# The causal attention stage of a decoder layer moves into the block of the feed-forward stage before it, and is ordered by token tile

## The chip, the cores and the metric

One Trainium2 chip, all 8 cores, no exchange between them. Two cores share one sequence of the batch of four; each reads the whole sequence (256 tokens) and writes half of its tokens. The metric is the device time of the slowest core, in microseconds (us).

## The reference, cut to what matters

Two decoder layers with a layer norm after every part. Before the change's place lies layer 0 (a causal attention with decay, a graph term with a top-76 mask, a ternary feed-forward part with Hadamard rotations); behind it lie a cross attention to a context and a mixture of 8 experts. The change concerns the causal attention of layer 1 and the preparation of the context for the cross attention:

```python
K_latent = X @ WKc_w.T                 # 64 wide
V_latent = X @ WVc_w.T
K = K_latent @ WKu_w.T
V = V_latent @ WVu_w.T
Q = X @ WQ_w.T + WQ_b                  # 16 heads of 16
scores = where(causal, Q K^T / sqrt(16), -1e9)
out = softmax(scores) V
out = out @ WO_w.T + WO_b
x = layernorm(x + out)
x = layernorm(x + cross_attention(x, ctx_512, ctx_512))
```

## The kernel before, in words

The 256 tokens of a sequence are two tiles of 128 (`TPS = 2`), index 0 and 1, also called the first and the second token tile. `M.X[:, i, :]` holds tile i, a token to a partition. From the causal stage on a core computes only its own tokens, 64 of each tile, 128 rows in all; keys and values are needed of all 256.

Every engine has its own written-out list of instructions; semaphores tie the lists. The lists are cut into blocks, and all engines meet at the end of a block. There are three blocks: `layer0` (ends with the two writes of `M.X` at L164), `causal`, and `cross_and_experts`.

`causal` runs so. TensorE (L1145) transposes both token tiles, and (L1149) picks out the own tokens by a multiplication with a selection matrix in `CST`. L1155 makes the latents, L1160 the queries (8 products), L1165 and L1168 the keys of the four head groups and the values. ScalarE adds the query bias in four instructions (L1274) and VectorE the constant row of the keys (L1338, two). The scores are computed twice, for two pairs of head groups: `first_pass` with queries as rows, where a mask is first written to the bank by a product with the identity (L1174), then the scores (L1179); VectorE takes the maxima (`maxima(pair, two)`, L1345); TensorE transposes them (L1194); VectorE adds them to the queries (`with_maxima`, L1353); then `second_pass` (L1203 mask, L1210 scores) with keys as rows, exponentials on ScalarE (L1284), `weigh` (L1223), `turn_sums`, `normalise`, `turn_back`, the product with WO (L1253, L1263), which is added to the own rows of X (L1247), the bias (L1378), and the norm. VectorE's order is `maxima(0,0)`, `maxima(0,1)`, `maxima(1,0)`, `with_maxima(0)`, `maxima(1,1)`, `with_maxima(1)`.

Into this stage the preparation of the cross attention is woven: VectorE splits the context into three bf16 parts (`split`, L176 to L182, tiles CS and CR), TensorE transposes them (L1258), ScalarE copies them to KX (L1301), GpSimd clears CS, QS, KX, VX and fills VX.

In the feed-forward stage TensorE has filler products on a tile WARM (`keep_clock`, L495). GpSimd takes a part of the Hadamard butterflies there (L776, L881) and writes the second token tile of X that the residual needs (L859).

Of the kernel before, what the change touches and what calls it, by code (L numbers as in the profile page):

```python
# [16 lines left out]
P = 128  # L17
# [36 lines left out]
C_SEL = C_KB + 1  # L54
C_OWN = C_SEL + HALF
C_MKQ = C_OWN + TPS * P
# [19 lines left out]
def shape_constants(half):  # L76
# [5 lines left out]
    sel = (np.arange(P)[:, None] == own[None, :]).astype(np.float32)  # L82
    place = np.zeros((P, TPS, P), np.float32)
    for t in range(TPS):
        place[:, t, t * HALF:(t + 1) * HALF] = sel
    mkq = np.where(np.arange(P)[:, None] > own[None, :], NEG, 0.0)
    token = np.concatenate([t * P + own for t in range(TPS)])
    mqk = np.where(np.arange(S)[None, :] > token[:, None], NEG, 0.0)
# [7 lines left out]
        p % 32 == DA, sel,  # L96
        place.reshape(P, TPS * P), mkq, np.zeros((P, HALF)), mkq, mqk], 1).astype(np.float32)
# [88 lines left out]
def build_decoder(nc, inp, out):  # L186
    ctx = ExitStack()
    with ctx:
# [34 lines left out]
        M.BQ = sb("BQ", [P, HA // G0])  # L223
# [14 lines left out]
        layer0(M)  # L238
        causal(M)
# [6 lines left out]
def layer0(M):  # L246
# [7 lines left out]
    with ExitStack() as local:  # L254
# [64 lines left out]
        r2, q2T = [r2_0, r2_1], [q2T_0, q2T_1]  # L319
        block = local.enter_context(nc.Block())  # L320
# [34 lines left out]
        def _(pe):  # L355
# [268 lines left out]
            keep_clock(4, 3)  # L624
            turn_hidden_rounded(1)
            down(0)
            down(1)

        @block.scalar
        def _(act):  # L630
# [135 lines left out]
            act.preload_act_table(ACT.Exp)  # L766

# [19 lines left out]
        def _(pool):  # L787
# [14 lines left out]
            nc.gpsimd.memset(GAM[:, 5:6], -1.0).then_inc(made, 1)  # L802
            pool.wait_ge(ld_near, 16)
# [84 lines left out]
            last_difference(1)  # L888
            normalised(1)
            for a in range(TPS):  # L890
                norm_root(M, pool, t, [a], M.stats, 2 * TPS + a + 1, M.rooted)

        @block.vector
        def _(dve):
# [165 lines left out]
            def normalised(a):  # L1060
                norm_apply(M, dve, Z[a], M.X[:, a:a + 1, :], [a], M.rooted, 2 * TPS + a + 1)
# [45 lines left out]
            normalised(1)  # L1107

def causal(M):
    nc = M.nc
# [3 lines left out]
    with ExitStack() as local:  # L1116
        def sb(name, shape, dt=F32):
            return local.enter_context(nc.sbuf_tensor("c_" + name, shape, dt))

        XT = sb("XT", [P, CH, S])  # L1120
        XQ = sb("XQ", [P, CH, P])
        LAT = sb("LAT", [P, S])
        QT = sb("QT", [P, NG, P])
        KT = sb("KT", [P, NG, S])
        VM = sb("VM", [P, TPS, HA, HEAD])
        NMX = sb("NMX", [P, NG, G0, HEAD])
        PR = sb("PR", [P, 2, G0, 2, QCOLS])
        CN = sb("CN", [P, 2, 2, P])
        RD = sb("RD", [P, 2, 2 * G0])
        NT = sb("NT", [P, D])  # L1130
# [632 lines left out]
```

## Time and profile before

| | us |
|---|---|
| median of 3 runs | 144.02 (143.98 to 152.3) |
| the profiled execution, its time | 144.28 |
| its span on core 1, the slowest with core 6 | 142.6 |
| spans of the eight cores | 138.7 to 142.6 |
| TensorE busy on core 1 | 114.5 (80%) |
| VectorE, ScalarE, GpSimd busy | 91.7, 68.1, 43.2 |

The profiled execution takes 1.7 us more than its longest span (what lies before the first and behind the last instruction), and 0.26 us more than the median. Times in the rows are counted from the first instruction of the core that is named.

### The profile page before, as it was taken

How to read it: one execution, taken by the hardware profiler on the slowest of the kernel's cores; microseconds unless marked ns; L12 is line 12 of the kernel's file. 1: busy time of each engine (PE TensorE's matmuls, PEld its weight loads, DVE VectorE, ACT ScalarE, POOL GpSimd, SP SyncE). 2: the span in 40 equal slices, each digit the busy share in tenths (PEclk: the TensorE clock that was granted, in tenths of full speed). 3: DMA queues.
4: the chain of work that ended last, by engine and by line, in shares of the span. 5: the costliest groups of instructions: out<-in, count | busy, mean ns of one | idle time of the engine just before them, and what ended most of it. 6: DMA issues, size and time to landing. Idle time of an engine off the chain costs nothing. (4 is left out here: it accounts for less than half of the span.)

```text
span 142.6 us, 2623 instructions; the slowest of 8 cores (138.7 to 142.6 us)
## 1 busy us (share of the span) xinstructions
PE 114.5 (80%) x990; PEld 72.4 (51%) x990; DVE 91.7 (64%) x246; ACT 68.1 (48%) x111; POOL 43.2 (30%) x81
## 2 busy tenths in 40 slices
PE   6999989997759789964699979840979977899960
PEld 2454354684514379842687546620745433544640
DVE  0038999987778999998272591347797651526631
ACT  3068899997574436663114006260436675032310
POOL 6046897224847347003770000003000000150002
PEclk9999999999999999999659999999569999999996
DMA  3999999899300000000000000000000000000001
GB/s 90 222 303 321 297 347 307 255 362 308 131 0 0 0 7 0 0 0 0 0 7 0 0 0 5 0 5 0 0 0 0 5 0 0 0 5 0 0 0 37
DMA packets 3180, 10.74 MB, mean 75 GB/s; under 512 B 608, under 2 KB 1120, under 8 KB 2528
## 3 DMA queue, kind: packets, MB, share of 16 engines
q1 hardware_dynamic: 3168, 10.57, 23.8%
q8 instruction: 8, 0.13, 0.4%
q14 instruction: 4, 0.03, 0.1%
HBM read 10.44 MB, written 0.13 MB: 74 GB/s over the span
## 5 line engine op out<-in xcount | busy, mean ns | idle before, releaser
L157 POOL TENSOR_SCALAR RS<-AG 128x1 f32<-128x1 f32 x7 | 3.7, 527 | 75.8 <-DVE AG L147 75.8
L664 ACT ACTIVATE PR<-PS,NEAR 128x1024 f32<-128x1024 f32 x12 | 12.9, 1122 | 0.9 <-PE PS L401 0.9
L1634 DVE TENSOR_REDUCE x_NM<-PS 128x4 f32<-128x1024 f32 x8 | 9.7, 1222 | 2.9 <-PE PS L1453 2.7
L1577 ACT ACTIVATE x_PR<-PS 128x512 f32<-128x512 f32 x16 | 8.6, 597 | 2.3 <-PE PS L1466 2.0
L825 POOL TENSOR_SCALAR_AFFINE_SELECT PR<-PR 128x1024 f32<-128x1024 f32 x8 | 8.6, 1096 | 0.6 <-ACT PR L664 0.6
L1444 PE MATMUL PS<-IDB,QS 128*128 128x128 bf16 x32 | 4.1, 278 | 5.2 <-DVE QS L178 5.2
L401 PE MATMUL PS<-QM,QK 32*128 32x512 f32 x48 | 6.8, 639 | 1.3 <-ACT PR L664 1.2
L1284 ACT ACTIVATE c_PR<-PS 128x768 f32<-128x768 f32 x4 | 3.0, 808 | 8.7 <-PE PS L1210 8.7
L1544 PE MATMUL PS<-GU,x_XT 128*128 128x512 f32 x16 | 7.1, 597 | 0.0
L1453 PE MATMUL PS<-KX,x_Q 128*128 128x256 bf16 x32 | 6.6, 346 | 0.3 <-ACT x_Q L1569 0.3
L928 DVE MAX8 M<-TK 128x8 f32<-128x256 f32 x18 | 6.7, 412 | 0.0
L1466 PE MATMUL PS<-x_Q,KX 128*128 128x512 bf16 x16 | 5.1, 383 | 1.8 <-ACT x_Q L1585 0.7
L421 PE MATMUL PS<-PR,VM 128*32 128x128 f32 x192 | 6.5, 276 | 0.0
L421 PEld LDWEIGHTS PS<-PR,VM 128*32 128x32 f32 x192 | 4.9, 110 | 3.1 <-issue 1.6
L932 DVE MATCH_REPLACE8 TK<-M,TK 128x256 f32<-128x256 f32 x16 | 6.4, 408 | 0.0
L1444 PEld LDWEIGHTS PS<-IDB,QS 128*128 128x128 bf16 x32 | 3.2, 128 | 6.1 <-DVE QS L178 5.6
L900 DVE TENSOR_SCALAR QM<-QK,NEAR 128x512 f32<-128x512 f32 x2 | 1.3, 700 | 7.6 <-ACT QK L634 7.6
L495 PE MATMUL PS<-WARM 128*128 128x512 bf16 x21 | 6.0, 379 | 0.0
L1345 DVE TENSOR_REDUCE c_NMX<-PS 128x4 f32<-128x1024 f32 x4 | 4.7, 1219 | 1.5 <-PE PS L1179 1.5
L359 PE MATMUL PS<-WARM 128*128 128x512 bf16 x10 | 4.4, 631 | 1.2 <-DVE WARM L896 1.2
L1569 ACT COPY x_Q<-PS 128x512 bf16<-128x512 bf16 x4 | 2.2, 588 | 6.4 <-PE PS L1444 6.4
L1475 PE MATMUL PS<-x_PR,VX 128*32 128x128 f32 x128 | 5.2, 279 | 0.1
(278 smaller groups left out, 291.2 us busy)
## 6 DMA issues: line engine op xcount, KB each, us to landing
GU<-in_GU SPq DMA_DIRECT2D x1, 2048.0 KB, 15.7
RAW<-in_gate SPq DMA_DIRECT2D x1, 1024.0 KB, 9.6
RAW<-in_up SPq DMA_DIRECT2D x1, 1024.0 KB, 12.7
RAW<-in_down SPq DMA_DIRECT2D x1, 1024.0 KB, 15.9
DN<-in_DN SPq DMA_DIRECT2D x1, 1024.0 KB, 17.4
CST<-in_const SPq DMA_DIRECT2D x1, 645.0 KB, 18.2
FIRST<-in_first SPq DMA_DIRECT2D x1, 512.0 KB, 4.8
WQ<-in_WQ SPq DMA_DIRECT2D x1, 512.0 KB, 17.0
```

Source lines behind the costliest of these rows:

```text
L401: nc.tensor.matmul(bank(M, 2 * (s % 3) + g % 2), KT[rows, o, kt * P:(kt + 1) * P], QM[rows, :, o, qt * P:(qt + 1) * P], start=True, stop=T ...
L421: last = nc.tensor.matmul(bank(M, 6 + qt)[32 * i:32 * i + 32, chunk * P:(chunk + 1) * P], VM[:, kt, V_AT[m] + chunk, i, :], PR[:, s, g % 2 ...
L495: nc.tensor.matmul(bank(M, at), M.WARM[:, 0:P], M.WARM[:, :], start=True, stop=True)
L664: nc.scalar.activation(PR[:, s, :, :, :].rearrange("p g i q -> p (g i q)"), bank(M, 2 * (s % 3), 2), ACT.Exp, bias=bias, scale=0.125).then ...
L825: nc.gpsimd.affine_select(out=v, in_=v, compare_op=ALU.is_ge, fill=0.0, base=0, pattern=[[0, 2 * I0], [1, P]], channel_multiplier=-1).then ...
L928: done[i] = t.inc(nc.vector.max(M8[:, i, :], TK[:, i, :] if k else SIM[:, i, :]))
L932: done[i] = t.inc(nc.vector.match_replace(TK[:, i, :], M8[:, i, :], TK[:, i, :] if k else SIM[:, i, :], LOWEST))
L1444: last = nc.tensor.transpose(bank(M, at).bitcast(BF16)[:, g * P:(g + 1) * P], pair, M.IDB[:, :])
L1453: last = nc.tensor.matmul(out[:, (g % 2) * S:(g % 2 + 1) * S], Q1[:, j, g, :], KX[:, half, j, :], start=True, stop=True)
L1544: last = nc.tensor.matmul(bank(M, EXPERTS + b), XT[:, c, :], M.GU[:, b, c, :], start=c == 0, stop=c == CH - 1)
L1577: nc.scalar.activation(PR[n % 3][:, kt, :, :].rearrange("p g q -> p (g q)"), bank(M, score_bank(n) + kt), ACT.Exp, scale=DX ** -0.5).then_ ...
L1634: nc.vector.tensor_reduce(NM[:, n // 2 * 2 * GX + n % 2:(n // 2 + 1) * 2 * GX:2], bank(M, 2 * (n % 2), 2).rearrange("p (g k) -> p g k", g=GX),
```

## The change

`causal` is no longer a block. A class `Causal` holds it, its instructions follow in each engine's list right behind those of the feed-forward part, in one block `layer0_and_causal`, and its tiles lie in memory that layer 0 is done with. The new functions, as they run on the engines:

- TensorE, `tensor(pe)`: masks of banks 0, 1 and 3 and four filler products ahead of the first wait; then by token tile: `turn_tokens(0)` waits only for the first write of X and transposes with a permutation that puts the core's own 64 tokens first (`perm`), so that the queries read the same tile and no selection is made. The query bias is a product with a row of ones (`biases`). The second pair's keys and queries stand behind the first pair's scores, and `first_pass(1)` stands behind `turn_maxima(0)`.
- VectorE: the maxima of the second pair stand behind `with_maxima(0)`; the copies of X and the split of the context are gone from it; XO is written behind XP.
- GpSimd: the clears of VX, CS, QS, KX stand at the very start of the kernel; the context is split (`context_parts`, 8 instructions) between `last_difference(1)` and the write of X in the feed-forward part.
- TensorE transposes the split context (`turn_context`) in place of three of four filler products of `keep_clock(4, 3)`; ScalarE copies it to KX ahead of its part of the causal stage.

```diff
-        layer0(M)
-        causal(M)
+        layer0_and_causal(M)
         cross_and_experts(M)
...
             turn_hidden_rounded(0)
-            keep_clock(4, 3)
+            attention.turn_context(pe)
+            keep_clock(1, 3)
             turn_hidden_rounded(1)
             down(0)
             down(1)
+            attention.tensor(pe)
...
             act.preload_act_table(ACT.Exp)
+            attention.scalar(act)
...
+            nc.gpsimd.memset(M.VX[:, :, :, :].rearrange("p k h w -> p (k h w)"), 0.0)
...
+            pool.wait_ge(made, 5)
...
             pool.wait_ge(ld_near, 16)
             pool.wait_ge(q_sb, CH)
...
             last_difference(1)
+            attention.context_parts(pool)
             normalised(1)
             for a in range(TPS):
                 norm_root(M, pool, t, [a], M.stats, 2 * TPS + a + 1, M.rooted)
+            attention.gpsimd(pool)
...
+        for r in (0, 1, 3):
+            first_mask(r)
+        keep_clock(4)
+        turn_tokens(0)
+        own_rows(0)
+        pe.wait_ge(M.late_loaded, 16 * 8)
+        latents(0)
+        first_mask(2)
+        biases(0)
+        pe.wait_ge(self.lat_sb, 1)
+        turn_tokens(1)
+        for n in range(2):
+            last = keys(n, 5, n * S, slice(0, P))
+        last.then_inc(self.k_ps, 1)
+        latents(1)
+        queries(0)
+        pe.wait_ge(self.lat_sb, 2)
+        pe.wait_ge(self.k_sb0, 1)
+        for n in range(2):
+            last = keys(n, 5, n * S + P, slice(P, S))
+        last.then_inc(self.k_ps, 1)
+        own_rows(1)
...
+        pe.wait_ge(self.q_sb0, 1)
+        pe.wait_ge(self.k_sb1, 1)
+        first_pass(0)
+        pe.wait_ge(self.own_sb, 1)
...
+        biases(1)
+        queries(1)
+        first_mask(5)
+        pe.wait_ge(self.k_sb1, 2)
+        first_mask(7)
+        pe.wait_ge(self.v_sb, TPS)
+        first_mask(6)
+        pe.wait_ge(self.q_sb1, 1)
+        first_mask(4)
...
+        turn_maxima(0)
+        first_pass(1)
+        second_pass(0)
+        turn_maxima(1)
+        second_pass(1)
+        pe.wait_ge(self.made, 1)
+        weigh(0)
+        turn_sums(0)
+        turn_back(0)
+        weigh(1)
+        turn_sums(1)
...
+        turned(0)
+        latents(0)
+        turned(1)
+        latents(1)
+        act.wait_ge(self.k_ps, 2)
...
+        link(pool, t, nc.gpsimd.tensor_copy(slot(0), src))
+        nc.gpsimd.tensor_copy(slot(3), slot(0))
+        nc.gpsimd.tensor_copy(slot(5), slot(0))
+        link(pool, t, nc.gpsimd.tensor_tensor(rest, src, slot(0), ALU.subtract))
...
-            maxima(0, 0)
-            maxima(0, 1)
-            maxima(1, 0)
-            with_maxima(0)
-            maxima(1, 1)
-            with_maxima(1)
+        maxima(0, 0)
+        maxima(0, 1)
+        with_maxima(0)
+        maxima(1, 0)
+        maxima(1, 1)
+        with_maxima(1)
...
-            norm_apply(M, dve, Y, M.XO, [0], M.rooted, NORMS_BEFORE + 1)
...
+        nc.vector.tensor_scalar(M.XO[:, 0, :], Y[:, 0, :], M.AG[:, 0, 0:1], M.RS[:, 0:1], ALU.subtract, ALU.mult)
```

In the excerpts of the instruction order below, the tiles that the causal stage takes over carry the names of layer 0: FIRST, RAW, Wk, Wv, Wg, QG and PR stand for its VM, KT (and others), NMX, XT, QT, LAT and PR. TensorE at the seam of the two stages, before:

```order
L571 MATMUL PS<-NEAR,PR 128x128 x8
L495 MATMUL PS<-WARM 128x512 x4
L571 MATMUL PS<-NEAR,PR 128x128 x8
L582 MATMUL PS<-TDT,PR 128x256 x16
L254 UNCONDITIONAL_BRANCH
L1140 UNCONDITIONAL_BRANCH
L1145 MATMUL PS<-NEAR,X 128x128 x4
L1149 MATMUL PS<-CST,X 128x64 x4
L1155 MATMUL PS<-c_XT,WCT 128x256 x2
L1160 MATMUL PS<-c_XQ,WQ 128x128 x8
```

and after the change:

```order
L571 MATMUL PS<-NEAR,PR 128x128 x8
L1160 MATMUL PS<-IDB,CS 128x128 x8
L495 MATMUL PS<-WARM 128x512
L571 MATMUL PS<-NEAR,PR 128x128 x8
L582 MATMUL PS<-TDT,PR 128x256 x16
L1176 MATMUL PS<-MQK,IDB 128x512 x3
L1173 MATMUL PS<-WARM 128x512 x4
L1181 MATMUL PS<-CST,X 128x128 x2
L1185 MATMUL PS<-X,CST 64x256
L1191 MATMUL PS<-Wv,WCT 128x128 x2
L1176 MATMUL PS<-MQK,IDB 128x512
L1197 MATMUL PS<-ONE,BQ 128x128 x2
```

The block's end is gone, three masks and four filler products stand where TensorE had nothing, the turned context stands between the two turns of the hidden tile, and the turn of X is two products of one tile instead of four. TensorE from the keys to the second scores, before:

```order
L1165 MATMUL PS<-c_LAT,WUT 128x256
L1168 MATMUL PS<-WUT,c_LAT 128x256
L1165 MATMUL PS<-c_LAT,WUT 128x256 x2
L1174 MATMUL PS<-MQK,IDB 128x512 x4
L1179 MATMUL PS<-c_KT,c_QT 128x256 x8
L1174 MATMUL PS<-MQK,IDB 128x512 x4
L1179 MATMUL PS<-c_KT,c_QT 128x256 x8
L1194 MATMUL PS<-NEAR,c_NMX 128x128 x2
L1203 MATMUL PS<-MKQ,IDB 128x384 x4
```

and after:

```order
L1239 MATMUL PS<-RAW,Wg 128x256 x8
L1208 MATMUL PS<-QG,WUT 128x256
L1250 MATMUL PS<-WUT,QG 128x256
L1208 MATMUL PS<-QG,WUT 128x256
L1250 MATMUL PS<-WUT,QG 128x256
L1197 MATMUL PS<-ONE,BQ 128x128 x2
L1203 MATMUL PS<-Wv,WQ 128x128 x4
L1176 MATMUL PS<-MQK,IDB 128x512 x4
L1265 MATMUL PS<-NEAR,Wk 128x128 x2
L1239 MATMUL PS<-RAW,Wg 128x256 x8
L1274 MATMUL PS<-MKQ,IDB 128x384 x4
```

Between the first scores (L1239) and the second ones now stand the second pair's keys, the values, the biases and queries, the masks and the turn of the first maxima; before, only four masks. GpSimd in the feed-forward part, after the change:

```order
L892 TENSOR_TENSOR PR<-PR 128x256
L1387 CAST CS<-CTX 128x16x8
L1388 COPY CS<-CS 128x16x8
L1389 COPY CS<-CS 128x16x8
L1390 TENSOR_TENSOR CR<-CTX,CS 128x128
L1391 CAST CS<-CR 128x16x8
L1392 COPY CS<-CS 128x16x8
L1393 TENSOR_TENSOR CR<-CR,CS 128x128
L1394 CAST CS<-CR 128x16x8
L870 TENSOR_SCALAR X<-Y,AG,RS 128x256
```

Before, the first and the last of these rows (there L881 and L859) stood next to each other.

## Rows read from the trace of the kernel before

**Rows 1.** Spans and mean granted clock of the two slowest of the eight cores.
```profile
core 1: 142.6 us, clock 0.955
core 6: 142.6 us, clock 0.944
```

**Rows 2.** Core 1 by stretch: busy time of each engine (instructions), granted clock, DMA.
```profile
70.50:95.03 24.53, 21.74 (x246) 15.70 (x246) 12.39 (x27) 6.84 (x15) 5.25 (x13) 0.93 0.00 1
67.50:70.80 3.30, 0.08 (x1) 0.01 (x1) 2.13 (x7) 0.00 (x0) 1.73 (x5) 1.00 0.00 0
71.80:75.00 3.20, 3.20 (x13) 2.84 (x13) 2.34 (x8) 0.37 (x1) 3.14 (x6) 0.50 0.01 3
94.99:100.16 5.17, 0.00 (x0) 0.00 (x1) 3.63 (x15) 1.16 (x2) 1.49 (x4) 0.89 0.01 3
```

**Rows 3.** Core 6 by stretch, the same columns.
```profile
68.65:94.64 25.99, 23.22 (x246) 17.19 (x246) 11.78 (x26) 6.83 (x15) 5.01 (x13) 0.87 0.01 2
```

**Rows 4.** Timeline of core 1 at the seam: start, duration, engine, line.
```profile
68.91 0.41 DVE L164 TENSOR_SCALAR X<-PR,AG,RS 128x256 f32<-128x256 f32 x1
70.09 0.41 DVE L164 TENSOR_SCALAR X<-PR,AG,RS 128x256 f32<-128x256 f32 x1 [0.77 <-POOL RS L158]
70.82 0.63 PE L1145 MATMUL PS<-NEAR,X 128*128 128x128 f32 x4 [3.24 <-PEq L254]
```

**Rows 5.** Timeline of core 1 up to the first scores.
```profile
76.69 1.14 ACT L1274 ACTIVATE c_QT<-PS,BQ 128x128 f32<-128x128 f32 x4 [1.81 <-PE PS L1160]
77.55 1.02 PE L1165 MATMUL PS<-c_LAT,WUT 64*128 64x256 f32 x4
79.67 1.15 PE L1179 MATMUL PS<-c_KT,c_QT 32*128 32x256 f32 x16
```

**Rows 6.** Timeline of core 1, the maxima and what stands around them.
```profile
80.97 3.49 DVE L1345 TENSOR_REDUCE c_NMX<-PS 128x4 f32<-128x1024 f32 x3 [1.54 <-PE PS L1179]
81.71 0.74 PEld L1179 LDWEIGHTS PS<-c_KT,c_QT 32*128 32x128 f32 x16 [0.42 <-issue]
84.71 1.22 DVE L1345 TENSOR_REDUCE c_NMX<-PS 128x4 f32<-128x1024 f32 x1
86.16 0.44 PE L1194 MATMUL PS<-NEAR,c_NMX 128*128 128x128 f32 x2
```

**Rows 7.** Durations on core 1, TensorE at the full clock, ScalarE and GpSimd.
```profile
59.11 2.05 PE L559 MATMUL PS<-CST,PR 128*128 128x128 f32 x16 [0.24 <-ACT PR L710]
44.97 0.37 ACT L694 COPY f_XT<-PS 128x256 f32<-128x256 f32 x1 [1.20 <-PE PS L500]
65.87 1.28 ACT L766 ACT_TABLE_LOAD   x1
94.13 2.03 ACT L1301 COPY KX<-PS 64x1024 bf16<-64x1024 bf16 x2
25.95 0.29 POOL L837 CAST IDB<-NEAR 128x128 bf16<-128x128 f32 x1
```

**Rows 8.** Timeline of core 1 in the feed-forward stage, VectorE, GpSimd and TensorE.
```profile
53.69 0.72 POOL L776 TENSOR_TENSOR PR<-PR 128x256 f32<-128x256 f32 x1 [0.50 <-DVE PR L781]
53.74 0.96 DVE L776 TENSOR_TENSOR PR<-PR 128x256 f32<-128x256 f32 x1
56.55 1.94 POOL L859 TENSOR_SCALAR X<-Y,AG,RS 128x256 f32<-128x256 f32 x1
56.77 0.68 DVE L781 TENSOR_TENSOR PR<-PR 128x512 f32<-128x512 f32 x1
59.90 1.28 DVE L971 SCALAR_TENSOR_TENSOR TDT<-RAW,HALVES,QK 128x1024 bf16<-128x1024 f32 x1
61.00 0.59 PE L495 MATMUL PS<-WARM 128*128 128x512 bf16 x2
64.56 1.09 PE L571 MATMUL PS<-NEAR,PR 128*128 128x128 f32 x8 [1.23 <-ACT PR L715]
```

**Rows 9.** Timeline of core 1 at the start, GpSimd.
```profile
10.73 1.76 POOL L806 TENSOR_SCALAR QM<-QK,NEAR 128x512 f32<-128x512 f32 x1 [7.58 <-ACT QK L634]
```

More of the change, by code:

```diff
@@ L53 @@
 C_KB = C_MAG + 1
[L54 to L56 removed]
+C_PERM = C_KB + 1
+C_MKQ = C_PERM + P
 QCOLS = P + HALF
@@ L81, in shape_constants @@
     own = half * HALF + np.arange(HALF)
[L82 to L86, printed above, removed]
+    order = np.concatenate([own, (1 - half) * HALF + np.arange(HALF)])
+    perm = (np.arange(P)[:, None] == order[None, :]).astype(np.float32)
+    mkq = np.where(order[:, None] > own[None, :], NEG, 0.0)
     token = np.concatenate([t * P + own for t in range(TPS)])
-    mqk = np.where(np.arange(S)[None, :] > token[:, None], NEG, 0.0)
+    key = np.concatenate([t * P + order for t in range(TPS)])
+    mqk = np.where(key[None, :] > token[:, None], NEG, 0.0)
     p = np.arange(P)[:, None]
@@ L1107, in _ @@
             normalised(1)
-def causal(M):
-    nc = M.nc
+            attention.vector(dve)
+class Causal:
     NG = HA // G0
@@ new lines, in second_pass, with weigh @@
+                        at = k * QCOLS + (P if kt else 0)
+                        last = nc.tensor.matmul(bank(M, 4 * pair + r)[:, at:at + (HALF if kt else P)],
+                                                KT[rows, n, kt * P:(kt + 1) * P], QT[rows, n, kt * HALF:P],
+                                                start=False, stop=k == 1 and kt == 1)
+                        if k and kt:
+                            last.then_inc(self.score[r], 1)
+        def weigh(pair):
+            pe.wait_ge(self.ex, 2 * (pair + 1))
+            for k in range(2):
+                n = 2 * pair + k
+                for kt in range(TPS):
+                    for r in range(G0):
+                        at = P if kt else 0
+                        last = nc.tensor.matmul(bank(M, pair)[HEAD * r:HEAD * r + HEAD, k * P + kt * HALF:(k + 1) * P],
+                                                self.VM[:, kt, n * G0 + r, :], self.PR[:, pair, r, k, at:at + (HALF if kt else P)],
+                                                start=not k and not kt, stop=k == 1 and kt == 1)
+            last.then_inc(self.pv, 1)
@@ new lines, in turn_sums, with turn_back @@
+        def turn_sums(pair):
+            pe.wait_ge(self.cn, pair + 1)
+            for k in range(2):
+                last = nc.tensor.transpose(bank(M, 2 + pair)[:, k * P:(k + 1) * P], self.CN[:, pair, k, :], M.IDF)
+            last.then_inc(self.oT, 1)
+        def turn_back(pair):
+            pe.wait_ge(self.normed, pair + 1)
+            nc.tensor.transpose(bank(M, 2 + pair)[:, 0:P], self.NT[:, pair * P:(pair + 1) * P], M.IDF).then_inc(self.nT, 1)
+        turn_maxima(0)
+        first_pass(1)
```

457 lines of the change are left out of this document (221 added, 236 removed).

## The prediction

> **What bounds the kernel now.** I read the spans of all cores first, then the busy time by stretch, then the timeline of the causal stage. Two cores end together at 142.6 us [rows 1], and by different ways: core 1 has its second write of X at 70.50 (70.09 + 0.41) [rows 4], core 6 at 68.65, but core 1 needs 24.53 us from there to the attention's output in VectorE's hands and core 6 needs 25.99 for the same instructions (246 products in both) [rows 2, 3]. The difference is the granted clock. TensorE has nothing from 67.5 to 70.8, and runs at half speed (the lower of its two levels, 1.2 GHz) from 71.8 to 75.0 on core 1 [rows 2]; core 6 keeps that level longer, its mean over the stage is 0.87 against 0.93 [rows 2, 3]. In this stretch TensorE is busy without a gap (3.20 of 3.20) [rows 2], so half speed there is path.
>
> The causal stage is one chain. Nothing overlaps until the first scores: TensorE begins at 70.82, although the first token tile is written at 69.32 (68.91 + 0.41) [rows 4]: both the wait for the second tile and the block's end lie between. The first scores start at 79.67 [rows 5]. Then VectorE is the bound: three maxima back to back in 3.49, one more of 1.22 that ends at 85.93 (84.71 + 1.22) [rows 6]. From there TensorE, VectorE and ScalarE pass tiles to and fro until TensorE's last product at 94.99, behind which it is idle for 5.17 us [rows 2], while VectorE and GpSimd do the norm and the query split. The change touches nothing in that idle stretch but the order of two writes.
>
> **The seam and the way to the first scores.** In the after kernel TensorE gets three masks and four filler products behind the last feed-forward product; at 0.21 each (a pair is 0.59 with its tail [rows 8], four more add 0.21 each) they fill about 1.5 us, from 67.6 to 69.1, and TensorE goes on with X at 69.35, when the first tile is there. So there is no idle stretch for the clock to fall after, and I take full speed. A 128x128 float product costs 2.05 / 8, less the tail, so 0.24, and some 0.15 until its end [rows 7]. From `turn_tokens(0)` to the second `own_rows` the queue holds 22 such units (turn 2 and 2, own rows 2 and 2, latents 2 and 2, biases 2, keys 2 and 2, queries 4) and one mask: 22 x 0.24 + 0.2 = 5.5. Of ScalarE's copies (0.37 each [rows 7]) the first two lie beside own rows, mask and biases, and the last, of the keys, beside the second own rows. 69.35 + 5.5 = 74.9, and with 0.2 for the chain first turn, copy, latents, where TensorE has less to do than the chain is long, first scores at 75.1. Before, 79.67 [rows 5]: 4.55 us earlier. Of these, about 1.5 come from the start at the first tile and without the block's end, 1.5 from the clock, and 1.5 from the two queue waits and the four bias instructions of ScalarE (1.14 [rows 5]) that go.
>
> ScalarE must be free for the first copy: its table load ends at 67.15 (65.87 + 1.28), and the two copies to KX (2.03) then end at 69.2; the first turned tile is there at 70.0 [rows 7]. Cover 0.8 us; if it went, the first copy would be late by what is missing. VectorE's second write of X may meet GpSimd's clears, which now follow at once at 70.05. It is needed only at about 71.5, so a delay of up to 1 us is covered.
>
> **The maxima.** VectorE starts 1.30 behind the first scores (79.67 to 80.97) [rows 5, 6], so at 76.4, and has two maxima done at 78.8 (2 x 1.2). Before, it had the next two right away. Now `first_pass(1)` has a long row of work ahead of it on TensorE: the first scores (1.1), keys and values (1.0 for two groups [rows 5]), six units of biases and queries (1.45), so the queries end at 78.8; ScalarE's copy of them (0.37), the last mask (0.2), the turn of the first maxima (0.25): start at 79.7. Before it started at 81.71 [rows 6]. VectorE gets scores at 81.0 and ends the fourth maximum at 83.4 instead of 85.93: of the 4.55 us only 2.5 are left, since VectorE now stands idle for about 1.8 us between the pairs. Bounds: if copy and mask hide entirely it is 2.9, if TensorE needs another 0.7 for the many changes between tile sizes, 1.8.
>
> **Behind the maxima.** TensorE starts the second turn of maxima 0.23 after VectorE's end (85.93 to 86.16), because `second_pass(0)` still ran [rows 6]; now it waits for VectorE alone, at 0.05: gain 0.2. The context's transposes and the own-row products leave the stretch before the output; they stood mostly beside VectorE's work: gain 0.05. XO behind XP: both lie before the block's end, no gain. Sum for the stage: 2.75.
>
> **The feed-forward part.** `turn_context` is 8 short products for three fillers, nearly the same length; TensorE waits 1.23 us ahead of 64.56 anyway [rows 8]. It needs the split at about 62.2. GpSimd starts it at 56.6, and its 8 instructions lie between a cast at 0.29 [rows 7] and twice the work of ours at 0.72 [rows 8]: 2.3 to 5.8 us, I take 3.5, since most are casts and copies, plus up to 1.3 behind TDT's 1.28 [rows 8]: at 60.1 to 61.4. Its cover ends at 63.7 (64.56 less the transposes and one filler). The write of X then follows, some 2 us, needed at 67.8. VectorE is the chain there, and two of its instructions read two tiles from SBUF while GpSimd now works: the last sum and TDT. Row against row: a 128x256 difference took 0.96 beside GpSimd's 0.72, longer than a 128x512 sum with 0.68; but that sum itself started after GpSimd's L859 and wasn't slowed; GpSimd was (1.94) [rows 8]. So between 0 and 2 x 0.72; I take 0.2.
>
> The Trainium skill (SBUF — State Buffer, "Who interferes with whom") says that a VectorE instruction with two SBUF inputs and a GpSimd instruction that reads SBUF exclude each other for an instruction's whole length, and that whoever comes first wins. The trace agrees with it in the stretched 0.96 and the stretched 1.94. By it alone each of the two VectorE instructions could wait for one GpSimd instruction; that is the port rival below.
>
> The clears at the kernel's start are covered: GpSimd idles 7.58 us before 10.73 on core 1 [rows 9], and all its work in the causal stage, of which these clears are a part, is 5.25 [rows 2]. The BQ and constant tables are smaller; their loads have long landed.
>
> **Sum.** Core 1: 2.75 - 0.2 = 2.55, so a span of 140.05. Core 6: the same and the 1.46 us (25.99 - 24.53) of its longer half-speed stretch [rows 2, 3], so 4.0, 138.6. Which core is last depends on whether one starts late again as core 1 did: between 138.6 and 140.05; with eight cores one is mostly late by something, and I take 139.5. That is 3.1 off the span; the profiled execution would be 144.28 - 3.1 = 141.2, and against the median of 144.02: **140.9 us**.
>
> **Rivals.**
> The clock falls all the same. Fillers and masks are in the queue, but TensorE's work until the first scores has small waits, and the context's place took fillers away. For it speaks that every core had a half-speed stretch here; against, that TensorE kept its full clock through waits of 1.23 us [rows 8]. One stretch of 3.2 us costs 1.46 us on every core: 142.4, and on a core like core 1 alone 142.9.
>
> VectorE's gap grows. `first_pass(1)` hangs on ScalarE, which must do the keys, the values in two copies and the queries in a row, with TensorE waiting between masks. 1.2 us more than I count gives 142.1.
>
> The port rival: the last sum and TDT each wait for one GpSimd instruction, 1.4 in all instead of 0.2: 142.1.
>
> The other side: the split on GpSimd holds TensorE. From 63.7 on, each us that it is late delays the second hidden tile, X and everything behind. To eat the whole gain it would have to end at 66.8, 1.27 us an instruction on average, where rows show 0.29 to 0.72; at 1.5 us each it ends at 68.6 and the time is 145.8. For it: the slots are written in runs of 8 elements, which none of these rows has.
>
> All cores as core 6, with the maxima at their better end: 139.5.
>
> **Chances.** Forecast, 139.7 to 141.9: 0.53. Better: 0.12. Clock: 0.10. Gap: 0.12. Port: 0.08. GpSimd: 0.05. A measurement of this kernel can tell about 2%, 2.9 us, so faster by over 2% means below 141.1: the better case and some two thirds of the forecast, 0.49. Slower by over 2%: 0.03, the far end of the GpSimd case. Within: 0.48. The range, 139.2 to 143.0, takes in the clock rival and the better case, and leaves out the GpSimd case and the tails.
>
> **What would show it.** Granted clock 1.00 on all cores from the seam to the second scores; TensorE's turn of X right behind the first write of X; first scores 5.8 us behind it; VectorE idle for about 1.8 us between the second and third maximum; the fourth ending 14 us behind the first write; `turn_context` without a wait. Wrong would make it: a half-speed stretch, a wait of TensorE for the split, the last sum or TDT at over 1 us or 1.5 us, or a later core.

## The result and the profile after

The changed kernel takes 141.48 us (median of 4 runs, 141.2 to 141.9) beside 144.41 for the kernel before on the same chip (median of 4 runs, 143.98 to 152.3). Against the 144.02 that three of these four give, the ratio is 0.983 with a 95% interval of 0.980 to 0.985, so the change is 2.5 us (2.2 to 2.9) faster. The forecast was 140.9 with a range of 139.2 to 143.0. In experiments 9 to 12 most executions, of the kernel before too, had two or more cores at about 0.80 of full speed from start to end, so there I compare the median span of the other, undisturbed cores (38 to 56 core spans of each kernel).

Spans and mean granted clock of the cores, kernel after (profiled execution, 141.37 us). These answer to [rows 1].
```profile
core 0: 139.7 us, clock 0.954
core 1: 138.8 us, clock 0.975
...
core 6: 138.9 us, clock 0.975
```
No core is at 142 any more, and most have the same clock. The causal stage of core 1, from the end of the first write of X to VectorE's start on the attention's output, and a stretch behind it (columns: busy time of TensorE, its weight loads, VectorE, ScalarE, GpSimd, then granted clock, DMA):
```profile
67.01:91.52 24.51, 21.30 (x247) 14.61 (x247) 9.75 (x18) 6.91 (x15) 2.63 (x8) 1.00 0.01 2
95.00:101.00 6.00, 4.08 (x27) 3.20 (x28) 4.87 (x18) 1.93 (x4) 0.60 (x1) 0.50 0.00 0
```
The clock is 1.00 through the whole stage, and the stage lasts 24.51 us on every one of the eight cores (24.50 to 24.52). Before, counted from the same instruction, it was 25.71 on core 1 (69.32 to 95.03) and 27.17 on core 6 (67.47 to 94.64) [rows 2 to 4]. The half-speed stretch behind the stage is still there (second row).

By "X" as a landmark I mean from here on the end of VectorE's first write of `M.X`. The way from there to the first scores on core 1, TensorE's timeline (start, duration, engine, line; answers to [rows 4, 5]). WARM is the tile of the filler products; the turned tokens and the latents now lie under the names Wv and QG, keys and queries under RAW and Wg.
```profile
65.76 1.03 PE L1173 MATMUL PS<-WARM 128*128 128x512 bf16 x4
67.07 0.71 PE L1181 MATMUL PS<-CST,X 128*128 128x128 f32 x4 [0.28 <-DVE X L161]
67.71 0.65 PE L1185 MATMUL PS<-X,CST 128*64 128x256 f32 x2
68.33 0.68 PE L1191 MATMUL PS<-Wv,WCT 128*128 128x128 f32 x4
68.85 0.38 PE L1176 MATMUL PS<-MQK,IDB 128*128 128x512 bf16 x1
69.16 0.71 PE L1197 MATMUL PS<-ONE,BQ 1*128 1x128 f32 x4
69.80 0.71 PE L1181 MATMUL PS<-CST,X 128*128 128x128 f32 x4
...
73.98 1.15 PE L1239 MATMUL PS<-RAW,Wg 32*128 32x256 f32 x16
```
TensorE takes the first tile 0.06 us behind its write (67.01 to 67.07) and then works without a gap for 6.91 us. A group of two float products (four instructions in the trace) mostly takes 0.64 from start to start where the forecast had 2 x 0.24.

VectorE's timeline on core 1 (answers to [rows 4, 6]):
```profile
66.60 0.41 DVE L161 TENSOR_SCALAR X<-PR,AG,RS 128x256 f32<-128x256 f32 x1
67.78 1.01 DVE L161 TENSOR_SCALAR X<-PR,AG,RS 128x256 f32<-128x256 f32 x1 [0.77 <-POOL RS L155]
75.25 2.36 DVE L1423 TENSOR_REDUCE Wk<-PS 128x4 f32<-128x1024 f32 x2 [0.90 <-PE PS L1239]
79.03 0.42 DVE L1434 TENSOR_TENSOR Wg<-Wg,PS 128x256 f32<-128x256 f32 x1 [1.42 <-PE PS L1265]
80.20 2.36 DVE L1423 TENSOR_REDUCE Wk<-PS 128x4 f32<-128x1024 f32 x2 [0.74 <-PE PS L1239]
```
The two pairs of maxima are 1.42 + 0.42 + 0.74 us apart (rounded, 2.59), where three of the four stood back to back before.

The feed-forward stage on core 1, GpSimd and VectorE (answers to [rows 8]); L1387 to L1394 are the eight instructions of the context's split:
```profile
53.99 0.49 POOL L1387 CAST CS<-CTX 128x128 bf16<-128x128 f32 x1
54.25 0.77 DVE L784 TENSOR_TENSOR PR<-PR 128x512 f32<-128x512 f32 x1
54.54 0.63 POOL L1388 COPY CS<-CS 128x128 bf16<-128x128 bf16 x1
...
56.96 0.29 POOL L1394 CAST CS<-CR 128x128 bf16<-128x128 f32 x1
57.23 1.24 POOL L870 TENSOR_SCALAR X<-Y,AG,RS 128x256 f32<-128x256 f32 x1
57.46 1.40 DVE L984 SCALAR_TENSOR_TENSOR TDT<-RAW,HALVES,QK 128x1024 bf16<-128x1024 f32 x1
59.80 0.61 PE L1160 MATMUL PS<-IDB,CS 128*128 128x128 bf16 x8
```
The split takes 3.3 us and is done 2.5 us before TensorE turns it, without a wait. The last sum (L784) went from 0.68 to 0.77 beside the first two instructions of the split. TDT went from 1.28 to 1.40, but beside GpSimd's write of X (L870): the write now stands behind the split and meets TDT, where before it had ended ahead of TDT (56.55 + 1.94, TDT at 59.90) [rows 8].

For the experiments I use the same landmarks on every core. "SW" is the start of VectorE's last write of that name in the feed-forward stage, "output" its start on the attention's output, "end" the end of the last norm.

| us | SW to X | X to first maximum | maxima, first start to last end | from there to the output | X to output | output to end |
|---|---|---|---|---|---|---|
| before, cores 0, 1, 4 | 13.69 | 11.63 to 11.65 | 4.95 | 9.10 | 25.7 | 44.95 to 45.41 |
| before, the other five | 13.69 | 12.62 to 13.13 | 4.95 | 9.10 | 26.7 to 27.2 | 45.49 to 45.69 |
| after, all eight | 13.91 | 8.25 | 7.30 | 8.96 | 24.51 | 44.93 to 45.29 |

### The profile page after: what moved, and what is told of

The parts are those of the page before. It is cut to its first block and busy times, and to the rows that moved or that the text cites. A ratio compares the mean times of both kernels' runs of the same rounds, so it can differ in the third digit from the quotient of the medians.

```text
span 139.7 us, 2629 instructions; the slowest of 8 cores (138.4 to 139.7 us)
## 1 busy us (share of the span) xinstructions
PE 112.4 (80%) x997; PEld 70.5 (50%) x1003; DVE 89.4 (64%) x236; ACT 69.1 (50%) x112; POOL 45.6 (33%) x90
## 5 line engine op out<-in xcount | busy, mean ns | idle before, releaser
L1546 PE MATMUL PS<-x_Q,KX 128*128 128x512 bf16 x13 | 4.3, 383 | 2.6 <-ACT x_PR L1657 1.1
L1423 DVE TENSOR_REDUCE Wk<-PS 128x4 f32<-128x1024 f32 x4 | 4.7, 1222 | 1.6 <-PE PS L1239 1.6
L1362 ACT ACTIVATE PR<-PS 128x768 f32<-128x768 f32 x4 | 3.0, 808 | 5.2 <-PE PS L1281 5.2
L359 PE MATMUL PS<-WARM 128*128 128x512 bf16 x10 | 4.4, 631 | 1.2 <-DVE WARM L909 1.2
L495 PE MATMUL PS<-WARM 128*128 128x512 bf16 x16 | 4.8, 379 | 0.1
## 6 DMA issues: line engine op xcount, KB each, us to landing
RAW<-in_gate SPq DMA_DIRECT2D x1, 1024.0 KB, 10.2
```

The source lines that it names most:

```text
L1546: nc.tensor.matmul(bank(M, score_bank(n) + kt), KX[:, half, j, kt * P:(kt + 1) * P], Q2[:, j, :, :].rearrange("p g q -> p (g q)"), start=T ...
```

## The experiments

Each ratio is against runs of the kernel before on the same chip.

**1. The kernel before with 14 fillers at the seam.** Only the clock is changed.
```diff
             down(1)
+            keep_clock(14, 3)
```


> The kernel before with one edit: 14 filler products on WARM behind the last feed-forward product of TensorE, so that it works through the stretch in which it had nothing. Question: how much of what the change brought is the clock, and how much the new order? In the change the stage from the first write of X to the attention's output takes 24.5 us on all cores; before it took 25.7 on cores with a short half-speed stretch and 27.1 on those with a long one. Clock theory: half speed costs 1.4 or 2.8 us, so this kernel's stage is 24.3 us on every core, granted clock 1.00 through it, and its time lies within 0.6 us of the changed kernel's (141.0 to 142.2). Order theory (the order by token tile and the block's end are worth 1 us or more by themselves): the stage stays at 25.2 or more, the time at 142.8 or more. If the clock falls all the same, it is 144.

Measured: 141.25 us (6 runs), ratio 0.983 (0.979 to 0.988), the same as the whole change. Core 1, the causal stage:
```profile
66.61:90.73 24.12, 21.36 (x252) 14.69 (x250) 12.72 (x26) 6.84 (x15) 5.87 (x15) 1.00 0.01 2
```
and the maxima on that core:
```profile
76.68 3.49 DVE L1346 TENSOR_REDUCE c_NMX<-PS 128x4 f32<-128x1024 f32 x3 [1.55 <-PE PS L1180]
80.41 1.22 DVE L1346 TENSOR_REDUCE c_NMX<-PS 128x4 f32<-128x1024 f32 x1
```
The old order, at the full clock, needs 24.12 us from X to the output (24.21 on one core), 0.39 less than the new one: 1.82 later to the first maximum (10.07 against 8.25), 2.35 shorter through the maxima (4.95 against 7.30), 0.14 longer behind them. With the feed-forward part's 0.22 the new order costs 0.6 us up to the output. About half of it comes back behind the output, where these cores take 45.07 to 45.65 against 44.93 to 45.30; experiments 9 and 10 leave 0.25. The gain of the change is the clock.

**2. The changed kernel without fillers and masks at the seam.**
```diff
-        for r in (0, 1, 3):
-            first_mask(r)
-        keep_clock(4)
         turn_tokens(0)
         own_rows(0)
+        for r in (0, 1, 3):
+            first_mask(r)
```


> The changed kernel without work on TensorE ahead of X: the three masks stand behind the first own rows, the four fillers are gone. TensorE is then idle for about 1.9 us instead of 0.3. If the seam's fillers are what holds the clock, granted clock falls to 0.50 in the stage on some or all cores and the time rises by 1.2 to 2.5 us over the changed kernel. If the shorter idle stretch alone is enough (the first token tile is taken 1.5 us earlier), the clock stays at 1.00 and the time is within 0.5 us of the changed kernel, the masks costing up to 0.4 on the path.

Measured: 144.29 us (14 runs, 143.64 to 149.08), ratio 0.999 (0.996 to 1.001): nothing is left of the gain. Ahead of the first scores the clock fell again, on cores 2, 3, 4 and 6 (rows in the last section); there the first maximum comes 10.36 to 10.41 behind X. On the other four, at full clock, it comes at 8.78: the masks stand on the path, 0.53. Cores 2, 3, 4 and 6 end last (141.4 to 141.9), and with them core 1 (141.5), which starts late and whose clock fell at 90.8 us, still ahead of the output, for another 0.9.

**3. The changed kernel waits for both tiles.**
```diff
-            pe.wait_ge(self.x_ready, i + 1)
+            pe.wait_ge(self.x_ready, TPS)
...
-        keep_clock(4)
+        keep_clock(10)
```


> The changed kernel, but the first turn of X waits for both writes of X, with ten fillers instead of four so that the clock holds. This undoes the start at the first tile alone. If TensorE's queue is the bound from the start to the first scores, the start moves by 1.8 us (both tiles are there 1.8 us after the first, since the second write is slowed to 1.0 us by GpSimd's clear) and the first scores and the end move with it: time +1.6 to 1.8 us over the changed kernel. If the second tile's wait would come on the path anyway, +0.5 or less.

Measured: 143.51 us (12 runs), ratio 0.996 (0.995 to 0.998). X to the first maximum 10.02 instead of 8.25 on every core; the maxima take 7.30 as in the changed kernel, and the stretch behind them 8.96 on six cores. On cores 6 and 7 the clock fell at 91 and 92 us, ahead of the output, and that stretch took 9.78 and 9.88; these two end last (141.5 and 142.7). The start at the first tile is worth 1.77 us to the new order. Of this 0.6 is the longer wait that the new order makes itself: the second write of X ends 1.78 behind the first, beside GpSimd's clear, and 1.18 in the kernel before. Without the start at the first tile the new order needs as long to its first maximum (10.02) as the old order, which by then has both pairs' keys and queries done (10.07).

**4. Fillers behind the stage's last product.** The half-speed stretch behind the stage, tried by itself.
```diff
         nc.tensor.matmul(bank(M, 4)[:, 0:D], self.OT[:, 1, :], M.WO[:, 1, :], start=False, stop=True).then_inc(self.y_ps, 1)
+        keep_clock(20)
```


> The changed kernel with 20 fillers behind the attention's last product, where TensorE is idle for 5.2 us and then works at half speed into the cross attention (6.5 us at 0.50 on every core, of which 3 to 5 us are work). If half speed there costs what it cost at the first seam, the granted clock stays at 1.00 and the time falls by 1.2 to 2.2 us below the changed kernel, to 139.3 to 140.3. If the chain there is VectorE's and ScalarE's, it falls by less than 0.5. If the fillers reach past the query's first products, it rises.

Measured: 143.0 us (6 runs), ratio 0.991 (0.988 to 0.995): 1.2 us slower than the changed kernel by the two ratios. The first two branches of the expectation missed; the time rose, as in its last branch, but the fillers held up the block's end and not the query's first products. On core 2:
```profile
92.02 4.48 PE L1173 MATMUL PS<-WARM 128*128 128x512 bf16 x20
94.84 0.41 DVE L1470 TENSOR_SCALAR XO<-RAW,AG,RS 128x256 f32<-128x256 f32 x1
96.80 0.23 DVE L177 CAST QS<-XP 128x128 bf16<-128x128 f32 x1 [1.55 <-PEq L250]
```
VectorE is ready at 95.25 and starts the next block at 96.80, behind TensorE's last filler (96.50): the block's end is a place where all engines meet. In the changed kernel that wait is 0.31. The output-to-end stretch is 46.1 to 46.3 on seven cores instead of 45.08, so 1.0 to 1.2 us more, of the 1.24 of the later start: the shorter half-speed stretch (3.4 us instead of 6.8) gave back 0 to 0.2. On core 6, whose clock did not fall there at all, the stretch is 45.54, so full speed gave back 0.8. Fewer fillers, which end before the block does, might keep some of that; no run tries it. The two slowest cores, 1 and 5 (141.7 and 141.1), also lost 0.9 ahead of the output, where their clock fell at 90.0 and 89.3.

**5. The second pair ahead of the first scores.** The old place, in the new form.
```diff
-        first_pass(0)
         pe.wait_ge(self.own_sb, 1)
...
         first_mask(4)
+        first_pass(0)
+        first_pass(1)
```
and on VectorE the third maximum ahead of adding the first pair's, as before.

> The changed kernel with one part undone: second pair's keys, values, biases and queries stand ahead of the first scores again, both first passes follow each other, and VectorE takes the third maximum before it adds the first pair's. The placing itself was worth something (theory of the prediction): what is moved ahead is 1.0 us of keys and values and 1.4 of biases and queries by the rows of the changed kernel, and the four masks 0.9, so the first maximum comes 10.5 to 11.3 us behind the first write of X instead of 8.25, the maxima take 4.95 instead of 7.30, and the stage from the first write to the attention's output gets 0 to 0.7 us longer than 24.51. Rival: the gap between the pairs is the price of the new order, and the copies hide beside the moved products; then the first maximum comes 9.5 to 10.0 behind, and the stage gets 0.4 to 1.1 us shorter, 23.4 to 24.1.

Measured: 146.07 us (12 runs), ratio 1.007 (1.004 to 1.011), 2.5% over the changed kernel's. Core 3, TensorE:
```profile
75.09 0.45 PE L1208 MATMUL PS<-QG,WUT 64*128 64x256 f32 x1 [0.61 <-DVE RAW L1417]
76.16 0.71 PE L1197 MATMUL PS<-ONE,BQ 1*128 1x128 f32 x4
76.80 1.16 PE L1203 MATMUL PS<-Wv,WQ 128*128 128x128 f32 x8
77.79 1.03 PE L1176 MATMUL PS<-MQK,IDB 128*128 128x512 bf16 x4
78.75 2.01 PE L1239 MATMUL PS<-RAW,Wg 32*128 32x256 f32 x32
```
The first maximum comes 12.45 us behind X, later than either theory gave: keys, biases, queries and masks all stand on the path, and the wait for own rows in VectorE's hands (0.61) too. The maxima take 4.95 again. The stage is 26.54 on the two cores with full clock, 2.0 longer than 24.51; on the others the clock fell near 83 to 86 us and it is 27.9 or more. So my rival, that the gap between the pairs is the price of the place, is wrong: in this form the place is worth 2.0 us. It is the form that costs, the work cut into products by token tile and the biases as products: with the same order of the pairs, experiment 1 needs 24.12 although it starts a tile later, and experiment 7, with wide products and the biases on the copies, 23.84.

**6. The biases on the copies again.**
```diff
-        biases(0)
...
-        biases(1)
...
-        nc.vector.tensor_copy(QT[:, 0:2, :].rearrange("p n q -> p (n q)"), bank(M, 4)[:, 0:2 * P]).then_inc(self.q_sb0, 1)
+        for n in range(2):
+            last = nc.vector.tensor_scalar(QT[:, n, :], bank(M, 4)[:, n * P:(n + 1) * P], M.BQ[:, n:n + 1], None, ALU.add)
+        last.then_inc(self.q_sb0, 1)
```
(and the same for the second pair on ScalarE).

> The changed kernel with the query biases added by the copies again (two instructions each on VectorE and ScalarE) and without the four bias products. The queue of small products is the path: each group costs its start and its end, and the two bias groups are spaced 0.64 us apart from the next in the changed kernel; then first maximum 0.5 to 0.7 us earlier than 8.25, the stage 0.4 to 0.9 us shorter than 24.51, time 140.5 to 141.0. Rival: the chain of copies sets the first scores and the products stand beside it; then the longer copies cost 0.2 to 0.4 us each and the stage is 24.5 to 25.0.

Measured: 142.03 us (6 runs) on a chip where before took 144.59; ratio 0.982 (0.977 to 0.986). Core 0, where the clock held, and core 2:
```profile
66.76:90.47 23.71, 20.27 (x239) 13.56 (x239) 9.93 (x17) 7.06 (x16) 2.64 (x8) 1.00 0.00 1
```
```profile
67.40:91.96 24.56, 21.30 (x239) 14.08 (x239) 9.94 (x18) 7.06 (x16) 2.65 (x8) 0.94 0.01 2
88.00:92.00 4.00, 3.02 (x15) 1.42 (x7) 0.96 (x4) 0.27 (x1) 0.00 (x0) 0.60 0.00 0
128.00:137.00 9.00, 7.76 (x29) 5.03 (x27) 3.57 (x12) 2.23 (x6) 0.00 (x0) 0.81 0.00 0
```
The first theory holds for the stage: first maximum 7.82 behind X (0.43 earlier), maxima 6.94 (0.36 shorter), stage 23.71, 0.80 less. The time shows none of it: on four cores the clock fell at about 89 us, while TensorE was still needed (0.7 to 0.9 us), and on four it was 0.81 of full speed from about 126 us to the end (output to end 46.5 to 46.8 instead of 45.1 to 45.4). The spans run from 137.5 to 140.7, and the slowest counts.

**7 and 8. Wide products.** Turns and own rows by token tile as in the changed kernel; latents and keys over 256 tokens in one product, as before; biases on the copies. In 7 all queries and the second pair's keys stand ahead of the first scores; in 8 the second pair's queries stand behind them. The core of 8:
```diff
         turn_tokens(0)
         own_rows(0)
+        pe.wait_ge(self.xT_sb, 1)
+        turn_tokens(1)
+        own_rows(1)
...
+            last = nc.tensor.matmul(bank(M, 7)[:, D:2 * D], M.WCT[:, c, :], XT[:, c, :], start=c == 0, stop=c == CH - 1)
+        queries(0)
+        for n in range(2):
+            keys(n, 5, n * S, slice(0, S)).then_inc(self.k_ps, 1)
...
         first_pass(0)
         queries(1)
```


> A new version of the stage from parts of both kernels: turns and own rows of X by token tile as in the changed kernel, behind masks and fillers; latents and keys over all 256 tokens in one product each as in the kernel before; biases on the copies; all four groups of queries ahead of the keys; second pair's keys ahead of the first scores; the old order of the maxima. If product groups are the path, first scores 7.3 us behind the first write of X (from rows: turn and own rows of the second tile end 3.1 behind, latents 1.0, queries 1.95, keys 0.44, copy 0.7), first maximum 8.4 to 8.8, maxima in 4.95, stage 22.3 to 22.9 us instead of 24.51: time about 139.5. Rival: the split by token tile is what brings the early first scores, and wide products wait for the second tile's copies; then first maximum at 9.5 to 10.0 as in the kernel before, and the stage 23.5 to 24.1.

> As the run before it in this call, but the second pair's queries and their copy stand behind the first scores; keys of all four groups ahead. If product groups are the path, first scores 6.6 us behind the first write, first maximum 7.7 to 8.0, and the second pair's scores ready when the first pair's maxima end (gap under 0.3 us), so the maxima take 4.95 to 5.3 and the stage is 21.7 to 22.5 us: time 138.7 to 139.5, the best of all so far. Rival: as in the changed kernel, masks, queries and copy behind the first scores leave VectorE idle, 1.0 to 1.5 us; then the stage is 22.7 to 23.3, no better than the run with the queries first.

Measured: 7 has 142.37 us, ratio 0.985 (0.980 to 0.989); 8 has 141.96, ratio 0.982 (0.977 to 0.987). At full clock the stage is 23.84 in 7 (first maximum at 9.75) and 24.00 in 8 (8.53, but 6.33 through the maxima). In 7 the rival's numbers came in (9.5 to 10.0 and 23.5 to 24.1). In 8 both branches were too good by 0.7 us or more; the gap between the pairs is the rival's (1.38), but the first maximum is 0.5 later than expected. TensorE of kernel 8, core 1:
```profile
68.34 0.65 PE L1185 MATMUL PS<-X,CST 128*64 128x256 f32 x2
69.57 0.68 PE L1181 MATMUL PS<-CST,X 128*128 128x128 f32 x4 [0.58 <-DVE X L161]
...
74.89 1.15 PE L1229 MATMUL PS<-RAW,Wg 32*128 32x256 f32 x16
75.97 1.16 PE L1192 MATMUL PS<-Wv,WQ 128*128 128x128 f32 x8
76.96 1.27 PE L1176 MATMUL PS<-MQK,IDB 128*128 128x512 bf16 x4
78.17 1.15 PE L1229 MATMUL PS<-RAW,Wg 32*128 32x256 f32 x16
...
81.42 0.34 PE L1259 MATMUL PS<-MKQ,IDB 128*128 128x384 bf16 x1 [1.25 <-DVE Wg L1415]
```
TensorE now waits 0.58 for the second write of X, the one that GpSimd's clear stretches; the changed kernel hides it under the first tile's latents. And here, too, queries and masks behind the first scores leave a gap between the pairs. All eight cores of this execution had 0.81 from about 126 us on.

**9 and 10. The two kernels again, on one chip.**


> The changed kernel itself once more, so that it stands beside the next kernels on one chip with more executions. Both theories expect the ratio of 0.983 again, within 0.004, and 24.51 us on every undisturbed core from the first write of X to the attention's output.

> The kernel before with the 14 fillers at the block's end, once more, now beside the changed kernel on one chip. That the clock is the whole gain expects the two within 0.5% of each other, this one perhaps 0.3 us faster (its stage is 24.12 us against 24.51, its feed-forward part 0.22 shorter, its part behind the attention up to 0.4 longer). That the new order is worth something by itself expects this one at least 1 us slower.

Measured, median span of undisturbed cores: before 141.75, changed 139.10, before with fillers 138.85. The order is that of the expectation, 0.25 us apart; on these cores the stages are 24.51 (25.42 on core 5, where the clock fell at 89.3) and 24.13, SW to X 13.90 and 13.69.

**11. The split early.**
```diff
             nc.gpsimd.tensor_copy(M.MQK[:, :], M.CST[:, C_MQK:C_MQK + S])
+            attention.context_parts(pool)
...
-            attention.context_parts(pool)
             normalised(1)
```
with a semaphore of its own for the context's load.

> The changed kernel with the context's split on GpSimd at about 27 us, behind the casts of the masks and with a semaphore of its own for the context's load, instead of beside VectorE's last sum and TDT in the feed-forward part. If the split beside VectorE is what lengthened that part, the stretch from the last SiLU product of VectorE to the first write of X goes from 13.91 back to 13.69 us on every core, and nothing else moves: 0.2 us, less than the time can tell. Rival: the 0.22 us come from the way TensorE and the queues stand there (the context's turn in the place of three fillers); then the stretch stays at 13.91.

Measured: SW to X 13.69 on all eight cores. The last sum and TDT, core 1:
```profile
54.72 0.68 DVE L785 TENSOR_TENSOR PR<-PR 128x512 f32<-128x512 f32 x1
57.84 1.27 DVE L985 SCALAR_TENSOR_TENSOR TDT<-RAW,HALVES,QK 128x1024 bf16<-128x1024 f32 x1
```
Median undisturbed span 138.85, 0.25 below the changed kernel. GpSimd's first copy (0.63 beside VectorE's sum) takes 0.29 there. The 0.22 us were the split's place: 0.09 beside the sum, and 0.12 by GpSimd's write of X, which it had pushed onto TDT.

**12. Copies, early split and four fillers behind the maxima.**
```diff
         turn_sums(0)
+        keep_clock(2, 0)
         turn_back(0)
         weigh(1)
+        keep_clock(2, 0)
         turn_sums(1)
```
on top of 6 and 11.

> Meant to beat both kernels. The changed kernel with the biases on the copies (0.79 us less in the stage where the clock held), the early split of the run before (0.22), and four filler products where TensorE waits for VectorE behind the maxima, two behind the turn of the first pair's sums and two behind the second pair's weighing, since the bias copies alone let the clock fall at about 88 us on half of the cores. If low activity of TensorE behind the maxima is what lets it fall there, the clock stays at 1.00 until 93 us on all cores, the stage is 23.7 to 23.9 us everywhere and the time 0.8 to 1.0 us below the changed kernel of this call. Rival: the fillers delay what waits behind them by 0.2 to 0.5 us, or the clock falls all the same, and later stages give the rest back; then no difference from the changed kernel.

Measured: SW to X 13.69, stage 23.72 on all eight cores, clock 1.00 until 91 us or later everywhere: in this execution it held through the stage, and the fillers delay nothing. That the fillers hold it is not shown by one execution, as it held on four of eight cores without them (experiment 6). Three executions without disturbed cores took 140.83, 140.96 and 141.58 beside 141.55 for the one such execution of the changed kernel and 144.07 and 145.25 for before; too few for an interval. The median undisturbed span is 138.55, 0.55 below the changed kernel and 3.2 below before. It is the best kernel of the study, but by half of the 1.0 us that its two stages gained: three cores had a longer half-speed stretch behind the stage, and two of them 0.81 at the end (output to end 45.7 to 46.7).

## Why the prediction came out

**The clock: right, and it is all there is.** The stage is at 1.00 on all cores. Priced at 1.5 us on core 1 and 1.46 more on core 6, together 3.0; experiment 1 measures 25.71 - 24.12 = 1.59 and 27.17 - 24.12 = 3.05. Experiment 2 shows that the fillers do it, not the order.

**First scores: the term that was mis-sized.** Forecast 5.8 us behind the first write of X, measured 6.97 (67.01 to 73.98). The step that failed is "22 x 0.24 + 0.2 = 5.5": 0.24 is what a product costs in a row of one shape [rows 7], and here every two products the queue changes tile, operand or bank. A group of two takes 0.64 from start to start, so each of some nine groups costs about 0.15 more than counted (0.64 - 2 x 0.24 = 0.16; the whole is 6.91 against 5.5). That the changes are the reason is read from the rows: the four queries, one longer row, take 0.98, as counted. Experiment 6 prices one such group at 0.43 net of the longer copies, where it stands ahead of the first scores.

**The gap between the pairs: right in kind, 0.3 too short.** Forecast: second pair's scores 4.6 us behind the first (75.1 to 79.7), measured 4.94 (73.98 to 78.92). The fourth maximum ends 15.55 us behind X, not 14. Of these 1.5 us, 1.2 are the first scores and 0.3 the pairs.

**Behind the maxima:** 9.10 to 8.96, so 0.14 less, forecast 0.25 less.

**The stage's sum failed.** Forecast 2.75 us on core 1 and 4.2 on core 6, measured 1.20 and 2.66. Of the 2.75, 1.5 were clock. The rest, 1.25 by the forecast, measured -0.39 against the old order at the same clock: what the start at the first tile brings (1.77) and the place of the second pair (2.0) is lost again to the form, the smaller groups and the bias products. Experiments 5 and 7, which differ in the form and have one order of the pairs, put 2.7 on it (26.54 against 23.84), with 0.8 for the biases in the changed kernel (experiment 6); the remainder is not separated. No rival had this. The lower bound for the maxima had 0.7 us for "the many changes between tile sizes", but between the pairs alone and not ahead of the first scores.

**The feed-forward part:** 0.2 taken, 0.22 measured, of which experiment 11 gives all back. That was the port rival's mechanism at a sixth of its price: 0.09 on the sum and 0.12 on TDT, and 0.2 and 0.34 on GpSimd's first two instructions (0.49 and 0.63 against 0.29 and 0.29). The Trainium skill (SBUF — State Buffer, "Who interferes with whom") has a VectorE instruction with two SBUF inputs and a reading GpSimd instruction exclude each other for a whole instruction. The trace agrees that they hold each other up, but not for a whole instruction: TDT starts 0.23 behind GpSimd's write of X, which runs for another 1.01, and gets 0.12 longer. Here the measurement decides. The split took 3.3 us, forecast 3.5, and ended 2.5 us ahead of its reader.

**The second write of X** was stretched by 0.6 by the clear, forecast "up to 1 us, covered"; it was covered, and stops being so once the queue is shorter (experiments 7 and 8). The clears at the start lie in idle time: GpSimd's L817 still waits 2.11 us behind them.

**Why the time was right all the same.** The stage missed by 1.5 us on each core, and two things that I had not counted made it good. Core 1 was last before because it was late: its SW stood at 55.63 where the others had 52.3 to 53.8. After, it stands at 53.10. Its 3.8 us are 2.5 of this, 1.2 of the stage, 0.3 behind it, less 0.2. I had left part of such lateness in the forecast (139.5 between 138.6 and 140.05). Core 6 gained 0.6 from an earlier start, 2.7 in the stage and 0.56 behind it, less 0.2. The last of these comes with the place of the second half-speed stretch, core 6 before and after:
```profile
99.38:106.20 6.82, 6.09 (x36) 4.22 (x36) 5.72 (x16) 2.25 (x5) 0.00 (x0) 0.50 0.00 0
```
```profile
95.02:101.85 6.83, 4.79 (x29) 3.39 (x30) 5.67 (x19) 2.25 (x4) 0.60 (x1) 0.50 0.00 0
```
It begins 3.4 us behind the output now, 4.7 before, so that less of TensorE's work falls into it (4.8 busy us against 6.1). That this earlier place is what saves the 0.56 is read from the rows, not tested by itself; the other cores of before, after and experiment 1 agree: where the stretch begins 3.8 us or more behind the output, output to end is 45.3 to 45.7, and where it begins at 1.4 to 3.5 and lasts 6.8 us, it is 44.9 to 45.1. The slowest core now is core 0, whose stretch lasts 10.2 us. So the number came out by luck: the clock was priced rightly, the order was not, and a core that was no longer late and a later stage that I had set at nothing filled the hole. Over many executions on one chip (experiments 9 and 10) the median core moved from 141.75 to 139.10, so 2.65 us.

## What to carry to other kernels

Where TensorE's clock falls ahead of a stage, price the fillers alone first: here one line gave what a rewritten stage gave, and every gain of the order has to be measured against the kernel at full clock. Starting on half of the data pays only if it brings more than the smaller groups of products cost; count a group by the spacing of small groups in the trace, not by the mean of a long row. Fillers have to end before the next place where all engines meet: 20 of them behind the stage cost 1.24 us there, more than the 0.8 that full speed gave back on the one core that kept it. With eight cores, a gain inside one stage shows in the time only if every core gets it, later stages included.

## What the runs showed of the hardware

- **A short idle time can be enough, and need not be.** In experiment 2 TensorE idles 1.8 us ahead of the stage (1.79 on core 1, 1.80 on core 3). On cores 2, 3, 4 and 6 the clock went to half speed (1.2 GHz) from about 68 us for 3.4 us, on 0, 1, 5 and 7 it stayed at 2.4 GHz. With 0.28 us idle (changed kernel) it stayed up on all eight, with 3.24 (before) it fell on all eight. The stretch on core 3, then core 1:
```profile
66.00:70.00 4.00, 2.64 (x9) 1.22 (x10) 2.24 (x5) 1.54 (x3) 3.59 (x10) 0.76 0.00 0
70.00:72.00 2.00, 2.00 (x10) 1.38 (x9) 0.00 (x0) 0.27 (x1) 0.08 (x1) 0.64 0.00 0
```
```profile
66.00:70.00 4.00, 2.21 (x13) 1.17 (x12) 3.06 (x8) 2.41 (x4) 2.73 (x7) 1.00 0.02 4
70.00:72.00 2.00, 2.00 (x15) 1.54 (x13) 0.00 (x0) 0.27 (x1) 0.96 (x5) 1.00 0.00 0
```
 X to first maximum is 10.4 on the first kind and 8.78 on the second.
- **The clock can also fall behind the maxima.** In kernels of the new order it went to half speed between 88.6 and 92.0 us, ahead of the output, on one core in each of experiments 2 and 9, on two in 3, 4 and 7 and on four in 6, for 0.7 to 0.9 us each time (8.96 to 9.64 or more). In experiment 5 it did so on six cores, from 83 to 86 us. With the old order at full clock (experiments 1 and 10) it did on none of 14 undisturbed cores. What decides which cores stays open.
- **A granted clock of 0.81 late in the kernel.** In experiments 5, 6, 7, 8 and 12 two to eight cores show 0.81 of full speed from 126 to 130 us on, until behind TensorE's last product (core 6 of experiment 6 below). It costs about 1.4 us (output to end 46.5 against 45.1). The changed kernel and experiment 1 show none in their profiled executions. Experiments 5 to 8 ran on one chip and 1 to 4, which show none, on another, so the chip may have a part in it; but 12 shows it on the chip on which the undisturbed cores of 9 to 11 do not; which kernels it takes and why stays open.
```profile
127.00:136.00 9.00, 7.24 (x28) 4.83 (x26) 3.75 (x13) 1.86 (x6) 0.22 (x1) 0.81 0.00 0
```
- **A clear on GpSimd holds up a VectorE write.** GpSimd's clear of 128x1024 (67.70, 0.95) began 0.08 us ahead of the second write of X, which took 1.01 instead of 0.41:
```profile
67.70 0.95 POOL L1399 MEMSET FIRST<- 128x1024 f32 x1
```
 The write ends 0.14 behind the clear (68.79, 68.65). The Trainium skill (SBUF — State Buffer, "Who interferes with whom") says that whichever of the two has the shared ports first blocks the other for its whole instruction; the trace agrees with a wait for the clear, though a whole 0.41 does not fit behind it.
